# Attention scores in two pairs of strips, half an image apart

### Which function is being tuned?

```
h = concat(tok(x), txt)                     # (16, 114, 256)
xn = layernorm(h)
c_kv = xn @ W_dkv.T                         # (16, 114, 128)
q_lat = einsum('bqhd,hdl->bhql', q(xn), k_eff)
attn = softmax(where(causal, q_lat @ c_kv.T / sqrt(16), -inf))
h = h + reshape(einsum('bhql,hld->bqhd', attn @ c_kv, v_eff))
x = layernorm(h)
w = routing_weights(x @ Wr)                 # 8 experts: exp of distances, inside a zone
h = h + sum_e w[e] * ((silu(x @ Wg[e]) * (x @ Wu[e])) @ Wd[e])
```

### What does the change do?

The ring becomes two pairs of banks (strips 0 and 1, strips 2 and 3), each with its own maximum and exponential of half the size, and the diagonal of the maxima gets two buffers. TensorE's work on an image is now two steps. `step_a(n)` writes the scores of image n + 1 into the first pair and beside them, matmul by matmul, the transposed scores of image n - 1 into the second. `step_b(n)` writes the transposed scores of image n into the first pair and the scores of image n + 1 into the second. The latents of a pair stand behind `step_a` of the odd image; values move to the even image, and the transposes of the maxima to the end of the image. The queues of ScalarE and VectorE are put into a new order around this, with the routing work of VectorE (`in_zone`, `largest`, `combined`) ahead of the second half of the maximum.

```diff
+            def two_heads(n, a, t):
+
+                for i in strips(a):
+                    last = pe.matmul(bank(i)[0:T, 2 * t * T:2 * (t + 1) * T].rearrange("p (a k) -> p a k", a=2),
+                                     queries_of(n, i, t), keys_of(n, i, t), start=False, stop=(t == 1), skip_group_check=True)
+                if t == 1:
+                    last.then_inc(s_ps, 1)
+
+            def one_head(n, a, j):
+
+                for i in strips(a):
+                    last = pe.matmul(bank(i)[0:T, j * T:(j + 1) * T], keys_of(n, i, j // 2)[:, j % 2, :],
+                                     queries_of(n, i, j // 2), start=False, stop=(j == NB - 1), skip_group_check=True)
+                if j == NB - 1:
+                    last.then_inc(st_ps, 1)
+
...
+            def step_a(n):
+
+                if n + 1 < NI:
+                    keys_wait(n + 1)
+                    if n == 0:
+                        pe.wait_ge(max_done, 1)
+                    else:
+                        pe.wait_ge(exp_done, 2 * n - 1)
+                    block_masks(0)
+                if n > 0:
+                    pe.wait_ge(mdiag_ready, n)
+                    pe.wait_ge(max_done, 2 * n + 2)
+                    maxima_and_masks(n - 1, 1)
+                triangles((causal if n + 1 < NI else None, causal_t if n > 0 else None))
+                for j in range(NB):
+                    if j % 2 == 0 and n + 1 < NI:
+                        two_heads(n + 1, 0, j // 2)
+                    if n > 0:
+                        one_head(n - 1, 1, j)
+
+            def step_b(n):
+
+                pe.wait_ge(mdiag_ready, n + 1)
+                if n + 1 < NI:
+                    pe.wait_ge(max_done, 2 * n + 3)
+                else:
+                    pe.wait_ge(exp_done, 2 * n - 1)
+                maxima_and_masks(n, 0)
                 if n == 0:
-                    pe.wait_ge(unit_set, 1 + 3 * NB)
-                if n == 1:
-                    pe.wait_ge(max_done, 1)
+                    pe.wait_ge(max_done, 2)
                 else:
-                    after(pe, exp_done, n - 1)
-                for i in range(NB):
-                    pe.matmul(bank(i)[0:T, 0:TC], later[strip(i), :], keys[strip(i), :].unsqueeze(1).to_broadcast([STRIP, NB, T]),
-                              start=True, stop=False, skip_group_check=True)
-                triangles(causal)
-                for t in range(2):
-                    for i in range(NB):
-                        last = pe.matmul(bank(i)[0:T, 2 * t * T:2 * (t + 1) * T].rearrange("p (a k) -> p a k", a=2),
-                                         queries_of(n, i, t), keys_of(n, i, t), start=False, stop=(t == 1), skip_group_check=True)
-                last.then_inc(s_ps, 1)
+                    pe.wait_ge(exp_done, 2 * n)
+                if n + 1 < NI:
+                    block_masks(1)
+                    triangles((causal_t, causal))
+                else:
+                    maxima_and_masks(n, 1)
+                    triangles((causal_t, causal_t))
+                for j in range(NB):
+                    one_head(n, 0, j)
+                    if n + 1 == NI:
+                        one_head(n, 1, j)
+                    elif j % 2 == 0:
+                        two_heads(n + 1, 1, j // 2)
...
             def maxima_transposed(n):
-                pe.wait_ge(max_done, n + 1)
+                pe.wait_ge(max_done, 2 * n + 2)
                 after(pe, mdiag_ready, n)
                 if n == 0:
                     pe.wait_ge(xl_ready, 1)
                     pe.wait_ge(tiles_set, 4 + BLOCKS - 1)
-                elif n % 2 == 0 and n // 2 + 1 < G:
-                    pe.wait_ge(xl_ready, n // 2 + 2)
-                if n in (9, 15):
-                    pe.wait_ge(x2l_ready, 2 if n == 9 else 3)
+                elif n % 2 == 1 and 1 < n and (n + 3) // 2 < G:
+                    pe.wait_ge(xl_ready, (n + 3) // 2 + 1)
+                if n in (8, 14):
+                    pe.wait_ge(x2l_ready, 1 if n == 8 else 3)
                 pe.transpose(trans[:, 0:T], mx[:, :], ident[0:T, 0:T]).then_inc(m_ps, 1)
...
-            scores(0)
+            first_scores()
             tokens_transposed(1)
-            embed(5, MOST)
+            embed(5, range(0, 3))
+            step_a(0)
             maxima_transposed(0)
-            scores(1)
             latents(1)
             project_v(0)
-            transposed_scores(0)
-            maxima_transposed(1)
+            step_b(0)
             project_qk(1, 0)
             project_qk(1, 1)
+            maxima_transposed(1)
+            embed(5, range(3, PT))
             tokens_transposed(2)
-            embed(5, REST)
             for n in range(1, NI):
-                if n + 1 < NI:
-                    scores(n + 1)
-                if n == 1:
-                    pe.wait_ge(z_ready, NTILE)
-                weighted(n - 1)
+                step_a(n)
                 if n % 2 == 1:
                     p = (n + 3) // 2
                     if p < G:
                         latents(p)
-                    if n == 9:
-                        route(0)
                 else:
+                    if n == 10:
+                        logits_back(0)
                     p = (n + 2) // 2
                     if p < G:
                         project_qk(p, 0)
+                    if p + 1 < G:
+                        tokens_transposed(p + 1)
+                    if p < G:
                         project_qk(p, 1)
-                    if n == 8:
-                        x2_transposed(1)
-                transposed_scores(n)
-                if n + 1 < NI:
-                    maxima_transposed(n + 1)
-                weighted_transposed(n - 1)
-                if n % 2 == 1:
-                    p = (n + 1) // 2
-                    if p < G:
-                        project_v(p)
-                    if n in (7, 13):
-                        x2_transposed(0 if n == 7 else 2)
-                    if n == 9:
-                        logits_back(0)
-                else:
-                    p = (n + 4) // 2
-                    if p < G:
-                        tokens_transposed(p)
                     if n == 14:
-                        weights_back(0)
                         pe.wait_ge(wh_ready, 1)
                         pe.wait_ge(wl_ready, PIECES)
                         pe.wait_ge(x2l_ready, 2)
                         pe.wait_ge(v_ready, G)
                         half_product(0, 0, 0)
+                if n == 1:
+                    pe.wait_ge(z_ready, NTILE)
+                weighted(n - 1)
+                if n in (7, 13):
+                    x2_transposed(0 if n == 7 else 2)
+                step_b(n)
+                weighted_transposed(n - 1)
+                if n % 2 == 1:
+                    if n == 7:
+                        x2_transposed(1)
+                    if n == 9:
+                        route(0)
+                    if n == 13:
+                        project_v(G - 1)
+                else:
+                    if n // 2 < G - 1:
+                        project_v(n // 2)
+                    if n == 14:
+                        weights_back(0)
+                if n + 1 < NI:
+                    maxima_transposed(n + 1)
```

On VectorE and ScalarE:

```diff
-            def maximum(n):
+            def maximum(n, a):
                 after(dve, m_ps, n)
-                dve.wait_ge(s_ps, n + 1)
-                dve.tensor_reduce(by_strip(mx[:, :])[:, :, 0:NB], banks().rearrange("p b (j k) -> p b j k", j=NB),
-                                  AX.X, ALU.max).then_inc(max_done, 1)
+                dve.wait_ge(s_ps, 2 * n + a + 1)
+                dve.tensor_reduce(by_strip(mx[:, :])[:, 2 * a:2 * a + 2, 0:NB],
+                                  pair(a).rearrange("p b (j k) -> p b j k", j=NB), AX.X, ALU.max).then_inc(max_done, 1)
 
             def maxima_out(n):
                 dve.wait_ge(m_ps, n + 1)
-                after(dve, st_ps, n)
-                dve.tensor_tensor(mdiag[:, :, :], trans[:, 0:T].unsqueeze(1).to_broadcast([128, NB, T]),
+                after(dve, st_ps, 2 * n - 2)
+                dve.tensor_tensor(mdiag[n % 2][:, :, :], trans[:, 0:T].unsqueeze(1).to_broadcast([128, NB, T]),
                                   column[:, 2 * PT + 2:2 * PT + 6].unsqueeze(2).to_broadcast([128, NB, T]),
                                   ALU.mult).then_inc(mdiag_ready, 1)
...
-            maximum(0)
+            maximum(0, 0)
+            maximum(0, 1)
+            low_x(1)
             maxima_out(0)
-            low_x(1)
+            maximum(1, 0)
+            low_latents(1)
             embedding_moments(4)
-            maximum(1)
-            low_latents(1)
+            maximum(1, 1)
+            queries_out(1)
             maxima_out(1)
-            queries_out(1)
             low_x(2)
             embedded(5)
             for n in range(1, NI):
                 if n + 1 < NI:
-                    maximum(n + 1)
```

(39 more changed lines are left out.)

### Where does the old version spend its time?

The page is one execution under the profiler, slowest core; times in us unless marked ns, Lnnn a source line. Parts: engine busy times, 40 slices in busy tenths (PEclk is TensorE's granted clock), DMA queues, the critical chain, the costliest instruction groups (busy, mean ns, idle before and its releaser), DMA issues.

```text
span 423.6 us, 9195 instructions
## 1 busy us (share of the span) xinstructions
PE 392.6 (93%) x3677; PEld 341.1 (81%) x3677; DVE 243.8 (58%) x534; ACT 185.7 (44%) x311; POOL 153.6 (36%) x220
## 2 busy tenths in 40 slices
PE   3988998999998779989999999999999999999993
PEld 2876777777787667979999899989999999999982
DVE  4788777777767783445873255663434434444352
ACT  5334436757756545458533364232323223222230
POOL 3272214465254313655632142333323333233330
PEclk9999999999999999989999999999999999999998
DMA  7740000020221122133002112012221101122001
GB/s 204 227 148 24 13 3 23 7 77 3 76 77 34 46 76 49 44 96 99 23 22 47 24 43 68 24 23 49 37 66 31 44 24 43 25 66 46 22 1 44
DMA packets 14210, 22.21 MB, mean 52 GB/s; under 512 B 1887, under 2 KB 12331, under 8 KB 14040
## 3 DMA queue, kind: packets, MB, share of 16 engines
q1 hardware_dynamic: 14168, 21.63, 18.7%
HBM read 19.09 MB, written 1.93 MB: 50 GB/s over the span
## 4 chain that ended last, share of the span: by engine, by line
PE 72%; DVE 10%; ACT 6%; issue 3%; POOL 3%; DMA 2%; SPq 1%; POOLq 0%; DVEq 0%; ACTq 0%
PE ring L89 12%; PE ring L90 11%; PE ring L91 11%; PE proj_a L89 4%; PE proj_a L90 4%; PE proj_a L91 4%; ACT probs L764 4%; PE trans L89 3%; PE trans L91 3%; PE trans L90 3%; PE ring L1555 3%; PE psY L1568 2%; DMA praw<-in_patches 2%; DVE mx L1075 2%; PE ring L1525 2%
## 5 line engine op out<-in xcount | busy, mean ns | idle before, releaser
L657 POOL TENSOR_TENSOR hf<-sg,wu 128x456 f32<-128x456 f32 x64 | 74.6, 1171 | 147.4 <-DVE wu L1297 107.2
L89 PE MATMUL ring<-x2h,expert_w_hi 128*128 128x456 f32 x252 | 93.1, 369 | 0.0
L90 PE MATMUL ring<-x2h,expert_w_lo 128*128 128x456 f32 x252 | 92.8, 368 | 0.0
L91 PE MATMUL ring<-x2l,expert_w_hi 128*128 128x456 f32 x252 | 92.3, 366 | 0.0
L1297 DVE TENSOR_TENSOR wu<-ring,wb 128x456 f32<-128x456 f32 x63 | 39.4, 631 | 83.8 <-PE ring L91 77.3
L880 ACT ACTIVATE sg<-ring 128x456 f32<-128x456 f32 x63 | 34.6, 551 | 108.6 <-PE ring L91 108.6
L1304 DVE TENSOR_TENSOR hl<-hf,hh 128x456 fp32r<-128x456 f32 x64 | 53.4, 839 | 28.1 <-ACT hh L887 26.0
L887 ACT CAST hh<-hf 128x456 fp32r<-128x456 f32 x64 | 36.2, 572 | 37.5 <-POOL hf L657 37.3
L89 PEld LDWEIGHTS ring<-x2h,expert_w_hi 128*128 128x128 f32 x252 | 47.3, 188 | 4.8
L91 PEld LDWEIGHTS ring<-x2l,expert_w_hi 128*128 128x128 f32 x252 | 47.3, 188 | 4.8
L90 PEld LDWEIGHTS ring<-x2h,expert_w_lo 128*128 128x128 f32 x252 | 47.3, 188 | 4.4
(11 more groups left out here) (255 smaller groups left out, 700.9 us busy)
## 6 DMA issues: line engine op xcount, KB each, us to landing
wb<-routing_rows SPq DMA_DIRECT2D x32, 228.0 KB, 3.1
stage<-in_expert_weights SPq DMA_DIRECT2D x8, 768.0 KB, 4.3
out_tokens<-res SPq DMA_DIRECT2D x8, 228.0 KB
praw<-in_patches SPq DMA_DIRECT2D x5, 324.0 KB
h<-in_txt SPq DMA_DIRECT2D x2, 616.0 KB
raw<-in_attn_weights SPq DMA_DIRECT2D x1, 1024.0 KB, 13.3
wproj<-in_W_proj SPq DMA_DIRECT2D x1, 768.0 KB, 6.8
h<-emb SPq DMA_DIRECT2D x16, 36.0 KB
```

Of the source, the lines that this page charges most:

```text
L89: pe.matmul(out, whi, xhi, start=first, stop=False)
L90: pe.matmul(out, wlo, xhi, start=False, stop=False)
L91: return pe.matmul(out, whi, xlo, start=False, stop=last)
L657: pool.tensor_tensor(hf[m][:, :], sg[m][:, :], wu[m][:, :], ALU.mult).then_inc(hf_ready, 1)
```

### What were the times without the change?

| what | value |
|---|---|
| median of three runs | 425.21 us |
| the profiled execution | 425.33 us |
| its span | 423.6 us |
| PE busy | 392.6 us, 93% of the span |
| DVE busy | 243.8 us, 58% |
| ACT busy | 185.7 us, 44% |
| POOL busy | 153.6 us, 36% |

### What happened to the run time?

Run time went up by 1.6%.

The changed kernel takes 431.88 us (median of four runs, 430.73 to 435.44) against 425.04 us (424.04 to 425.48) for the kernel before in the same rounds: a ratio of 1.016, 95% interval 1.0121 to 1.0198. Its profiled execution took 435.44 us with a span of 433.7 us. The stage behind attention is the same length in both traces (257.1 us from the first expert matmul into the ring to the end). Of the 10.1 us between the two spans, 8.3 us lie in the attention stage and 1.7 us in a later start of it.

What follows compares the result with a forecast made beforehand. One circle through all four ring banks was taken to set attention's pace. Removing 8.6 us and adding 3.0 + 1.0 + 1.0 + 1.4 = 6.4 gains 2.2 of 425.2 us: 423.0 us, between 418.5 and 427.0.

Steps and rivals of the forecast that it cites:

- extra half-filled step: Attention, both ends: the two strips at either end run alone, one step more, adding 1.4 us.
- Half a maximum: Attention, VectorE: reading half the scores for their maximum takes about 1.1 us, against 2.05 us for the whole.
- half an exponential: Attention, ScalarE: the exponential of half the scores takes about 0.92 us, against 1.69 us for the whole.
- 8.6 us of waits removed: Attention, TensorE: most of 7.1 us of waits on exponential and maximum goes, perhaps 1.5 us more at the end.
- 5.0 us of new ones: Attention, TensorE: waits coming back, 3.0 us in odd images, 1.0 in even ones, 1.0 in images 13 and 15.
- The odd images' waits: Images 1, 3, 5, 11: 0.60 us of transposes cannot cover about 1.35 us of half a maximum; some 0.75 us each.
- images 13 and 15: Late attention: no latents to cover half an exponential, so TensorE waits about 0.5 us in each.
- seven waits of 0.15 us in even images: Attention, even images: TensorE waits about 0.15 us in each of the seven, 1.0 us in the sum.
- The contrary case: Attention: odd waits of 1.5 us each and half-groups running less well side by side; about 428 us; slower had 0.28.
- one circle that sets the pace: Attention before: scores, maximum, transposed scores, exponential in turn, about 6.6 us and 0.6 us handing over, keep TensorE waiting.
- the 7.1 us of waits: Attention before, TensorE: 4.0 us for the exponential and 3.1 us for the maximum, most of it expected to go.
- The new circle: Attention after the change: the circle with halved reads falls to about 6 us, below TensorE's own work of about 6.7 us.

### Why was the prediction wrong: the waits moved instead of going, and TensorE's clock fell behind them?

**Outcome and cause.** Forecast were 423.0 us (418.5 to 427.0) and a faster kernel at 0.60; measured were 431.88 us against 425.04, slower by 1.6%. Main cause: TensorE's many short waits in attention became fewer ones, most of 1.0 to 1.75 us, no smaller in sum, and its granted clock fell from 2.4 to 1.2 GHz behind some of them. In three traces of the changed kernel the attention stage took 133.3 to 134.0 us against 125.7 us; the time in its falls, times what the clock lacks there to full speed, comes to 5.1 us in each of them, and three traces of the kernel before have no fall in this stage. At full clock the new order is still 2.6 to 3.2 us slower (an estimate: the stage less 5.1 us), half of it an extra half-filled step (the lag makes the first and the last step run with one pair of banks alone, so there is one step more). Most of the timed runs had about two falls fewer than the profiled ones (431 to 433 us at a mean clock of 0.988 to 0.989, 434 to 435 us at 0.981 to 0.982), so the 6.8 us between the medians are, by estimate, about 3 us of the waits and the step, 2 to 3 us of the clock, and for the rest a start of the stage that came 0.9 us or more later.

**Right: the prices.** Half a maximum was put at 1.1 us and took 1.105; half an exponential at 0.92 and took 0.93. The two halves of the ring did come apart: the waits of TensorE on the exponential ahead of the next scores (4.0 us) and on the maximum ahead of the transposed scores (3.1 us) nearly vanished. A step that mixes both kinds of scores runs as well side by side as one kind did: 1.45 us from the first matmul of the step at 98.83 us to the transposes behind it at 100.28, and 1.46 us (94.75 to 96.21) before. The extra half-filled step, put at 1.4 us, is seen in two places. The half-filled step at the start of attention takes 1.43 us (46.01 to 47.44 us of the changed kernel), nearly as long as a full one. And with the maximum made short in both kernels (16 of 114 keys read), TensorE's busy time in the stage is 116.3 us against 113.1, of which 1.7 us are the half clock and about 1.5 us are left for the step.

**Wrong: the balance of waits.** The forecast had 8.6 us of waits removed and 5.0 us of new ones added, beside the 1.4 us of the step; it failed at what is added. Of the old 12.2 us of idle time about 11 us went, more than forecast, and yet TensorE is now idle in the stage for 13.3 us, of which 12.1 us are new waits. The odd images' waits, put at 0.75 us each, took 1.09, 1.42, 1.55 and 0.72 us in images 1, 3, 5 and 11; images 13 and 15, put at about 0.5 us, waited 1.57 and 1.03 us ahead of the weighted sums; and four waits were not in the sum at all: 1.75 us ahead of the second step of image 11 (VectorE was in the routing distances), 1.0 us for the normalised tokens in image 7, 1.25 us in image 13, where the bank that takes the transposed maxima still held normalised tokens, and 0.75 us in image 14 behind the routing weights. The expected seven waits of 0.15 us in even images did not show; there the values of a pair are multiplied ahead of the transposes of the maxima.

**Why the odd waits were twice the estimate.** The estimate took VectorE to be free when the step ends; in image 3 it was in statistics until 76.31 us, 0.75 us after ScalarE had taken the same step up. With the side work of images 5, 6 and 9 moved behind the maximum, the wait behind image 5 fell from 1.55 to 0.68 us, near the 0.75 us of the estimate. Yet the kernel took 430.83 us with it, as other waits came: 1.84 us in image 7, where the normalisation that TensorE waits for now took 1.51 us in place of 0.66, and 1.88 us at the transposes behind image 11. That the maximum is what TensorE waits for in the new order shows in a second way: with it made short the changed kernel gained 4.4 us and the kernel before 3.1 us.

**Not in the forecast at all: the clock.** The contrary case named there (1.5 us behind each odd image and half-groups that run less well side by side, 428 us) has about the time that the waits and the extra step alone come to, 425.2 us and 2.6 to 3.2 us, but not by its own terms: only two of the four odd waits came near 1.5 us, and the half-groups ran as well as before. The rest is mostly the clock. With spare multiplications in seven of the waits and VectorE's side work moved, the kernel took 427.83 us against 430.83 us with the side work alone moved: seven of its ten runs kept a mean clock of 0.993 or more and took 426.6 to 428.1 us, and the three at 0.988 or 0.989 took 431.0 to 432.9. The spare multiplications without the moved side work took 431.75 us, no less than the changed kernel, three of four runs at its mean clock of 0.988. The Trainium skill, "TensorE: Matmul & The Clock Gate", section "What's actually happening", says that a gate sets the array's clock by how busy TensorE has been of late. The traces agree in the main: each fall in the stage of the changed kernel follows a wait of 1 us or more. They also show that the length of one wait does not decide it: behind the wait of 1.4 us in image 3 the clock never fell in three traces. What a fall costs seems to depend on the place. The two groups of runs of the changed kernel, about two falls apart, differ by 4.0 us. Behind attention, the one fall that most traces have lacks 1.7 us as well and costs 1.0 us: from the first expert matmul to the end it is 257.0 or 257.1 us in eight traces of all kernels here with it and 256.0 us in three without.

**Also wrong: one circle that sets the pace.** The forecast took scores, maximum, transposed scores and exponential as one circle of 6.6 us and some handing over, and the 7.1 us of waits as its price. With the maximum of the kernel before cut from 2.05 us to 0.42 us that circle is 1.6 us shorter, below TensorE's own work; yet attention fell by only 3.0 us, the waits on the maximum, and those on the exponential stayed (4.3 us, nine times, against 4.0 us, eight times). The reading that fits is that each wait goes by what stands behind its own hand-over in TensorE's queue. That the waits on both nearly went with the change is so; the reason given for it was not the right one. The new circle, put at about 6 us, comes to 5.5 us by the forecast's own terms (twice 1.44, then 1.1, 0.92 and 0.6); nothing hangs on that, as either is below TensorE's own 6.7 us.

**Left open.** Which waits bring a fall was not worked out. No run made the exponential alone short in the kernel before, so what its 4.0 us of waits were worth is not shown. Why the transfer of the projection weights landed later in the traces of the new order (7.3 to 8.7 us, against 5.9 to 7.3) is open as well; at equal landing (7.3 us) both orders start the stage at 41.7 us.

### What carries over to other kernels?

When a pipeline is cut into two lagged halves, list for each hand-over what the busiest engine has of its own to do behind it, image by image; if that is less than the half of the reading plus its handing over, the wait returns at a new place. Before that, make each suspected wait nearly free in the kernel as it is, one at a time: here a short maximum gave 3.0 us and left the waits on the exponential as they were, which no sum of the two could have told. And on TensorE look at the granted clock beside the waits: here new waits of the same sum brought falls that lack 1.7 us of clock each, where the old ones brought none.

### What did the runs show of the hardware that was not expected?

Some small operations of VectorE took several times their usual length while GpSimd was splitting expert weights. In the kernel with the side work moved, one normalisation took 1.51 us, against 0.66 us for the same one in the changed kernel and 0.40 us for the shortest of its form in the kernel before, and TensorE then waited 1.84 us for it. First the kernel with the side work moved, then the short one:

```profile
103.21 1.51 DVE L1114 TENSOR_SCALAR x2n<-h,rstd,offset 114x256 f32<-114x256 f32 x1
103.30 2.54 POOL L629 TENSOR_TENSOR expert_w_lo<-stage,expert_w_hi 128x512 fp32r<-128x512 f32 x2
...
104.82 0.39 PE L1660 MATMUL trans<-ident,x2n 114*128 114x114 f32 x2 [1.84 <-issue]
```

```profile
159.28 0.40 DVE L1106 TENSOR_SCALAR x2n<-h,rstd,offset 114x256 f32<-114x256 f32 x1
```

In the changed kernel two operations on 114x32 elements in the routing distances took 1.28 and 1.22 us beside GpSimd's pieces of about 1.3 us, where most of their kind take 0.19 us; they stand right ahead of the maximum for which TensorE waits 1.75 us in image 11. The Trainium skill, "SBUF — State Buffer", section "SBUF: two separate sides", says that VectorE and GpSimd share a pair of ports as an exclusive lock, held for a whole instruction, where the operation of VectorE runs in a two-port mode or has two inputs in SBUF. The lengths are near to it: the long normalisation ends at 104.72 us and the first of GpSimd's two pieces at about 104.57. But it is recorded as starting 0.09 us ahead of that piece, the one of 0.66 us ran beside such pieces as well, and no run here took GpSimd's work away, so the cause is not shown.

The clock did not go by the longest wait. The kernel before waits 1.22, 1.41 and 1.43 us within 13 us near the end of attention and kept its full clock there:

```profile
144.13 0.47 PE L1520 MATMUL ring<-keys,later 32*114 32x456 f32 x4 [1.22 <-ACT probs L764]
147.97 0.47 PE L1550 MATMUL ring<-mdiag,keys 32*114 32x456 f32 x4 [1.41 <-DVE mx L1075]
155.29 0.47 PE L1550 MATMUL ring<-mdiag,keys 32*114 32x456 f32 x4 [1.43 <-DVE mx L1075]
```

Yet waits of 0.75 and 1.03 us near the end of attention in the changed kernel (165 to 168 us of its first trace) were followed by a fall in each of its three traces.
